# Cross-attention with ScalarE's row copies and normalisation, joined with an expert layer laid out in sets of 16 experts

### Which function is being tuned?

```python
def xattn(q, k, v, mask, Wq, bq, Wk, bk, Wv, bv, Wo, bo):      # 16 heads of 8
    qh, kh, vh = proj(q, Wq, bq), proj(k, Wk, bk), proj(v, Wv, bv)
    score = jnp.einsum('bhtd,bhsd->bhts', qh, kh) / math.sqrt(8)
    score = jnp.where(mask[:, None, :, :] == 0, jnp.float32(-60000.0), score)
    out = jnp.einsum('bhts,bhsd->bhtd', jax.nn.softmax(score, axis=-1), vh)
    return out.transpose(0, 2, 1, 3).reshape(B, -1, 128) @ Wo.T + bo

def ffn(x, gate_w, gate_bias, Wg, Wu, Wd, Sg, Su, Sd):          # x: (4096, 128)
    rw = route(x)         # (4096, 64): sigmoid scores, 4 of 8 groups, 8 of 64 experts, scaled
    expert_out = jax.vmap(lambda g, u, d: silu(x @ g.T) * (x @ u.T) @ d.T)(Wg, Wu, Wd)  # 64 x 88 rows
    routed = jnp.einsum('eth,te->th', expert_out, rw)
    return routed + silu(x @ Sg.T) * (x @ Su.T) @ Sd.T          # shared expert, 176 rows

x = x + xattn(layernorm(x), ctx, ctx, mask, ...)
x = x + ffn(layernorm(x), ...)
```

### Which lines change?

In the expert layer the weight rows are put in another order on the host: the 64 experts form 4 sets of 16, and a block of 128 rows holds 8 rows of each of the 16 experts of a set, so that the 11 blocks of a set have the same expert at the same place. One `expand` for each set then serves 11 blocks; ScalarE copies it from its bank to a tile in SBUF (`spread`), which `hidden` multiplies by in place of the bank. The loops over turns of 4 blocks are written out, a chunk being the loop's body.

In attention the copies of the row maxima and both normalisations go from VectorE to ScalarE (with a negated mean and a product on GpSimd for the shift); the context comes transposed from the host, so its transposes and the copy of them are gone; the stacked keys go through bank 6 in place of bank 0; and the 16 uses of bank 6 in a chunk stand in a new order, two for each unit, one ahead of `mask_and_max` and one behind it.

```diff
         USES = {
-            "inner": ["selq2", "wo", "xt", "ct", "selq3", "x2t", "gate", "q", "selq0", "k", "selq1", "v", "rwt"],
+            "inner": ["v", "selk1", "selq2", "wo", "xt", "selk2", "x2t", "gate", "selq3", "selk3", "q", "k", "selq0",
+                      "selk0", "selq1", "rwt"],
...
# SyncE, for the chunk after
-                sp.wait_ge(s_ct, c)
-                sp.dma_start(c_in[:, :, :], c_v[bass.ds(c, 1)].squeeze(0)).then_inc(s_c, 16)
+                sp.wait_ge(s_kp, c)
+                sp.wait_ge(s_vp, c)
+                sp.dma_start(cnt[:, :], c_v[bass.ds(c, 1)].squeeze(0)).then_inc(s_c, 16)
...
# ScalarE, attention
-            def copy_cnt(c, place=MAIN):
-                a.activation(cnt[:, :], place[0], ACT.Copy).then_inc(place[1], 1)
+            def normalise(dst, src, rstd_, shift_, signal):
+                for b in range(CB):
+                    ins = a.activation(dst[:, b, :], src(b), ACT.Identity, bias=shift_[:, b:b + 1],
+                                       scale=rstd_[:, b:b + 1])
+                ins.then_inc(signal, 1)
...
+            def copy_rows(c, u):
+                n = NU * c + u
+                p0 = 64 * (u % 2)
+                wait(act, s_mxt, n + 1)
+                wait(act, s_st, n - 1)
+                a.activation(max_rows[p0:p0 + 64, :], bank(7)[p0:p0 + 64, 0:T], ACT.Copy).then_inc(s_rows, 1)
...
             def chunk(c, prev, nxt):
                 for u in range(NU):
+                    copy_rows(c, u)
+                    if u == 0 and prev:
+                        copy_v(c)
+                    if u == 1:
+                        stack_q(c, 2)
...
                     exp(c, u)
...
+                    if u == 0:
+                        stack_k(c, 1)
+                    if u == 1 and nxt:
+                        norm_x(c + 1)
...
+                    if u == 2 and prev:
+                        norm_x2(c - 1)
...
# ScalarE, expert layer
+            def spread(c, q):
+                wait(act, s_rwe, NS * c + q + 1)
+                wait(act, s_h, (c - 1) * RB + RS + SB * (q + 1))
+                a.activation(w_x[:, q, :], bank(4 + q % 2), ACT.Copy).then_inc(s_wx, 1)
...
-                with act.Fori(0, RR // RU) as turn:
-                    turn_of_blocks(n + turn * RU + RS)
+                for r in range(RR):
+                    silu(n + (RS + r), r)
+                    high(n + (RS + r - 1), r + 1)
+                    if r % SB == 3 and r // SB + 1 < NS:
+                        spread(c, r // SB + 1)
...
# VectorE
-            def copy_rows(c, u):
-                n = NU * c + u
-                p0 = 64 * (u % 2)
-                wait(dve, s_mxt, n + 1)
-                wait(dve, s_st, n - 1)
-                v.tensor_copy(max_rows[p0:p0 + 64, :], bank(7)[p0:p0 + 64, 0:T]).then_inc(s_rows, 1)
...
                 for u in range(NU):
-                    copy_rows(c, u)
                     if u + 1 < NU:
                         row_max(c, u + 1)
...
-                    dve.wait_ge(s_rwe, routed + 1)
-                    v.tensor_tensor(h_f[:, k % 2, :], gu[:, k % 2, :], bank(4 + k % 2), ALU.mult).then_inc(s_h, 1)
+                    c, r = routed
+                    if r % SB == 0:
+                        wait(dve, s_wx, NS * c + r // SB + 1)
+                    v.tensor_tensor(h_f[:, k % 2, :], gu[:, k % 2, :], w_x[:, r // SB, :], ALU.mult).then_inc(s_h, 1)
...
# TensorE
-            def select_k(c, b, maxima):
+            def select_k(c, b, done, place=MAIN):
                 wait(pe, s_kl, c + 1)
-                wait(pe, s_max, maxima)
-                select(bank(0), b, (k_hi, k_lo), k_sel, s_ks)
+                wait(pe, place[1], done)
+                select(place[0], b, (k_hi, k_lo), k_sel, s_ks)
...
-            def expand(n, c, k, block):
-
-                wait(pe, s_h, n - 1)
-                t.matmul(bank(4 + k % 2), onehot_s[:, bass.ds(block * 128, 128)], rwt[:, bass.ds(c * CT, CT)],
+            def expand(c, q):
+
+                wait(pe, s_wx, NS * c + q - 1)
+                t.matmul(bank(4 + q % 2), onehot_s[:, q, :], rwt[:, bass.ds(c * CT, CT)],
                          start=True, stop=True).then_inc(s_rwe, 1)
...
-                        gate_and_up(n + r + (RS + k), c, k, r + k)
-                        expand(n + r + (RS + k), c, k, r + k)
-                        down(n + r + k, k, r + (k - RS))
...
+            def routed(c, r):
                 n = c * RB
-                gate_and_up(n + RS + k, c, k, k)
-                expand(n + RS + k, c, k, k)
-                if k == 0:
+                gate_and_up(n + (RS + r), c, r, r)
+                if r % SB == 2 and r // SB + 1 < NS:
+                    expand(c, r // SB + 1)
+                if r == 0:
                     wait(pe, s_yc, c)
-                down(n + k, k, RR + k if k < RS else k - RS, start=k == 0)
+                down(n + r, r, RR + r if r < RS else r - RS, start=r == 0)
...
# host
+    order = ((SE * q + k // SR) * EI + SR * i + k % SR).reshape(NE * EI)
```

More of the change, by code:

```diff
@@ L43 @@
 RU = 4
+SE = 16
+SR = 128 // SE
+SB = EI // SR
+NS = NE // SE
 CHAIN_FIRST, CHAIN_INNER = 4, 27
@@ L95, in build @@
         rwt = sb("rwt", [128, NC * CT], F16)
-        x_in, c_in = sb("x_in", [128, CB, D], F32), sb("c_in", [128, CB, D], F32)
+        w_x = sb("w_x", [128, NS, CT], F32)
+        x_in = sb("x_in", [128, CB, D], F32)
         m_in = sb("m_in", [128, CB, T], I32)
@@ L105, in build @@
         rstd, rstd2 = sb("rstd", [128, CB], F32), sb("rstd2", [128, CB], F32)
+        nmean, nmean2 = sb("nmean", [128, CB], F32), sb("nmean2", [128, CB], F32)
+        shift, shift2 = sb("shift", [128, CB], F32), sb("shift2", [128, CB], F32)
         spare_p, spare_v = sb("spare_p", [128, 8], F32), sb("spare_v", [128, 16], F32)
@@ L231, in tail @@
             return TAIL_USES.index(use)
-        def start(c):
-            return before(c, "selq2")
         def after(c, use):
@@ L313, in deviation @@
                 wait(pool, s_xn, c)
-                g.tensor_tensor(rstd[:, :], var[:, :], minus_half[:, :], ALU.pow).then_inc(s_rs, 1)
+                g.tensor_tensor(rstd[:, :], var[:, :], minus_half[:, :], ALU.pow).then_inc(s_rp, 1)
+                wait(pool, s_rp, c + 1)
+                g.tensor_tensor(shift[:, :], nmean[:, :], rstd[:, :], ALU.mult).then_inc(s_rs, 1)
             deviation(0)
@@ L366, in deviation2 @@
                 wait(pool, s_xn2, c)
-                g.tensor_tensor(rstd2[:, :], var2[:, :], minus_half[:, :], ALU.pow).then_inc(s_rs2, 1)
+                g.tensor_tensor(rstd2[:, :], var2[:, :], minus_half[:, :], ALU.pow).then_inc(s_rp2, 1)
+                wait(pool, s_rp2, c + 1)
+                g.tensor_tensor(shift2[:, :], nmean2[:, :], rstd2[:, :], ALU.mult).then_inc(s_rs2, 1)
             pool.wait_ge(s_m, 16)
@@ L388, in chunk @@
                         deviation(c + 1)
-                    if u == 4 and nxt:
+                    if u == 5 and nxt:
                         low_q(c + 1)
@@ L393, in chunk @@
                     if u == 1 and prev:
-                        v_spread(c, start(c))
+                        v_spread(c, after(c, "v"))
                     if u == 2 and prev:
@@ L453, in copy_xnt, with norm_x, norm_x2 @@
                 a.activation(xnt[:, :], place[0], ACT.Copy).then_inc(place[1], 1)
-            def copy_cnt(c, place=MAIN):
-                wait(act, s_ct, c + 1)
-                wait(act, s_kp, c)
-                wait(act, s_vp, c)
-                a.activation(cnt[:, :], place[0], ACT.Copy).then_inc(place[1], 1)
+            def normalise(dst, src, rstd_, shift_, signal):
[3 more added lines that the diff above has]
+                ins.then_inc(signal, 1)
+            def norm_x(c):
+                wait(act, s_rs, c + 1)
+                wait(act, s_xt, c)
+                normalise(xn, lambda b: x_in[:, b, :], rstd, shift, s_xn)
+            def norm_x2(c):
+                wait(act, s_rs2, c + 1)
+                wait(act, s_x2t, c)
+                normalise(xn2, lambda b: x2[:, bass.ds(c * CT + b * D, D)], rstd2, shift2, s_xn2)
+            def copy_rows(c, u):
[4 more added lines that the diff above has]
+                a.activation(max_rows[p0:p0 + 64, :], bank(7)[p0:p0 + 64, 0:T], ACT.Copy).then_inc(s_rows, 1)
             def copy_q(c, place=MAIN):
@@ L484, in stack_k @@
                 wait(act, s_sts, 2 * n - 2)
-                a.activation(k_st[:, b % 2, :, :].rearrange("p j t -> p (j t)"), bank(0), ACT.Copy).then_inc(s_kst, 1)
+                a.activation(k_st[:, b % 2, :, :].rearrange("p j t -> p (j t)"), place[0], ACT.Copy).then_inc(place[1], 1)
             def stack_q(c, b, place=MAIN):
@@ L533, in _ @@
             act.wait_ge(s_proj, 16 * 5)
-            copy_cnt(0, head("ct"))
-            copy_xnt(0, head("xt"))
             copy_k(0, head("k"))
             high_k(0, after("head", "k"))
+            norm_x(0)
+            copy_xnt(0, head("xt"))
             copy_q(0, head("q"))
```

(149 more changed lines are left out.)

47 lines of the change are left out of this document (18 added, 29 removed), and 6 rows, old and new, of the table USES.

### Where does the old version spend its time?

The page is one execution under the profiler, slowest core; times in us unless marked ns, Lnnn a source line. Parts: engine busy times, 40 slices in busy tenths (PEclk is TensorE's granted clock), DMA queues, the critical chain, the costliest instruction groups (busy, mean ns, idle before and its releaser), DMA issues.

```text
span 1205.7 us, 28981 instructions
## 1 busy us (share of the span) xinstructions
PE 1123.0 (93%) x8464; PEld 560.4 (46%) x8464; DVE 788.0 (65%) x1520; ACT 591.0 (49%) x1013; POOL 561.6 (47%) x545
## 2 busy tenths in 40 slices
PE   6988888888887899999999999999999999999998
PEld 3555555555564334444444444444444444444443
DVE  3467778677676786666666666666666666666665
ACT  3444544444433545555555555555555555555554
POOL 5144244243310455555555555555555555555554
PEclk8998999898897999999999999999999999999999
DMA  4011221121100000000000000000000000000000
GB/s 162 20 53 40 55 57 41 54 57 26 33 2 1 1 0 0 1 0 0 9 0 0 0 9 0 0 9 0 0 9 0 0 0 9 0 0 9 0 0 17
DMA packets 25705, 20.30 MB, mean 17 GB/s; under 512 B 2000, under 2 KB 25424, under 8 KB 25552
## 3 DMA queue, kind: packets, MB, share of 16 engines
q1 hardware_dynamic: 25680, 19.96, 5.7%
HBM read 17.86 MB, written 2.10 MB: 17 GB/s over the span
## 4 chain that ended last, share of the span: by engine, by line
PE 84%; DVE 9%; issue 4%; ACT 2%; POOL 1%; DVEq 0%; ACTq 0%; POOLq 0%
PE ps L1168 20%; PE ps L1170 19%; PE ps L1169 19%; PE ps L1041 6%; PE ps L1183 6%; PE ps L993 2%; PE ps L1020 2%; PE ps L1027 1%; PE ps L990 1%; DVE score L739 1%; PE ps L958 1%; DVE sum_r L708 1%; PE ps L1005 1%; PE ps L946 1%; PE ps L960 1%
## 5 line engine op out<-in xcount | busy, mean ns | idle before, releaser
L422 POOL TENSOR_TENSOR k_st<-p_s,q_st 128x512 f16<-128x512 f32 x368 | 426.7, 1160 | 403.2 <-ACT q_st L599 386.2
L594 ACT ACTIVATE p_s<-ps 128x512 f32<-128x512 f32 x368 | 219.7, 597 | 381.1 <-PE ps L1170 380.7
L860 DVE TENSOR_TENSOR p_s<-p_s,ps 128x512 f32<-128x512 f32 x368 | 253.0, 688 | 220.7 <-PE ps L1170 150.0
L1168 PE MATMUL ps<-x2t_hi,w_hi 128*128 (+1 forms) x736 | 279.9, 380 | 1.8 <-ACT rwt L528 1.2
L869 DVE TENSOR_TENSOR p_s<-p_s,ps 128x512 f32<-128x512 f32 x352 | 242.2, 688 | 60.1 <-DVE p_s L860 39.7
L1169 PE MATMUL ps<-x2t_lo,w_hi 128*128 (+1 forms) x736 | 279.2, 379 | 0.0
L1170 PE MATMUL ps<-x2t_hi,w_lo 128*128 (+1 forms) x736 | 279.2, 379 | 0.0
L599 ACT ACTIVATE q_st<-p_s 128x512 f16<-128x512 f32 x368 | 228.9, 622 | 11.0 <-DVE p_s L869 9.1
L1168 PE MATMUL ps<-q_st,w_hi 128*128 128x512 f16 x368 | 139.6, 379 | 7.5 <-POOL k_st L422 6.7
L1170 PE MATMUL ps<-q_st,w_lo 128*128 128x512 f16 x368 | 139.5, 379 | 0.0
L1169 PE MATMUL ps<-k_st,w_hi 128*128 128x512 f16 x368 | 139.5, 379 | 0.0
(11 more groups left out here) (128 smaller groups left out, 1087.0 us busy)
## 6 DMA issues: line engine op xcount, KB each, us to landing
w_in<-w_all_dram SPq DMA_DIRECT2D x48, 184.0 KB, 2.4
x_in<-x_dram SPq DMA_DIRECT2D x8, 256.0 KB, 3.3
c_in<-ctx_dram SPq DMA_DIRECT2D x8, 256.0 KB, 3.7
m_in<-mask_dram SPq DMA_DIRECT2D x8, 256.0 KB, 2.8
out_dram<-xn SPq DMA_DIRECT2D x8, 256.0 KB, 2.3
onehot_s<-onehot_dram SPq DMA_DIRECT2D x1, 1408.0 KB, 10.2
sel_s<-sel_dram SPq DMA_DIRECT2D x1, 512.0 KB, 7.2
cst<-consts_dram SPq DMA_DIRECT2D x1, 98.0 KB, 3.3
```

The costliest lines, as they stand in the source:

```text
L422: g.tensor_tensor(h_lo[:, k % 2, :], h_f[:, k % 2, :], h_hi[:, k % 2, :], ALU.subtract).then_inc(s_hl, 1)
L594: a.activation(sg[:, k % 2, :], bank(k % 2), ACT.Silu).then_inc(s_sg, 1)
L860: v.tensor_tensor(gu[:, k % 2, :], sg[:, k % 2, :], bank(2 + k % 2), ALU.mult).then_inc(s_gup, 1)
L1168: t.matmul(out, w_hi[:, w_at], a, start=start, stop=False)
```

### How fast was the old version?

| | |
|---|---|
| median of 3 runs | 1210.25 us (1203.51 to 1210.58) |
| the profiled execution's own time | 1207.5 us |
| its span | 1205.7 us, granted TensorE clock 0.976 |
| TensorE (PE) busy | 1123.0 us, 93% |
| VectorE (DVE) busy | 788.0 us, 65% |
| ScalarE (ACT) busy | 591.0 us, 49% |
| GpSimd (POOL) busy | 561.6 us, 47% |

### What was expected?

The prediction took TensorE to bound the expert layer, then a chain through GpSimd after the change. From 1210 us it took 34 for the expert layer and 33 for attention, giving 1143 us, between 1112 and 1176.

### Did it help?

The edit cost 3.5% of the run time.

The change makes the kernel slower: 1262.43 us (median of 4 runs, 1242.71 to 1264.59) against 1210.41 us (4 runs, 1203.51 to 1214.84) before. The ratio is 1.035, 95% interval 1.019 to 1.050. The ratio leaves out runs more than 1.5% above the fastest of their kernel, here two of the four after (1263.65 and 1264.59 us), so it is smaller than the ratio of the two medians. The slowdown is outside the noise, as the fastest run after (1242.71) is above the slowest before; its size is less certain. The profiled execution took 1263.65 us, with a span of 1261.7 us and a granted clock of 0.971, where before it was 0.976.

A forecast was written before the change was run, and what follows sets the result against it.

The forecast's parts named there:

- block of 2.05 us: Expert layer: a two-block chain of 4.1 us sets 2.05 us for one block, where nine matmuls need 1.94.
- the four ScalarE copies in a chunk: Expert layer: ScalarE's four copies in each chunk were claimed to fit in its idle time.
- strongest way to a slower kernel: ScalarE holds row copies, costing 40 us in attention; a slower GpSimd remainder eats the expert gain: about 1225 us.
- 320 matmuls 0.215 us apart: Expert layer: removed expansions, 40 of 44 in each of 8 chunks, giving 69 us if TensorE stayed the limit.
- chain of 4.1 us: Expert layer, two blocks: down to Silu 1.49 us, conversion 0.50, to remainder 0.84, remainder 1.16, hand-over about 0.12.
- hand-over to TensorE: Expert layer: step from GpSimd's remainder to the next down product, estimated at about 0.12 us.
- 33 us here: Attention: total gain counted, 25 us from row-maxima waits and 8 from context transposes and the keys' wait.
- 25 from TensorE's waits for the copied rows: Attention: ScalarE copies row maxima earlier; of 39 us of TensorE waiting, 25 us counted as gain.
- 8 from the context's transposes and the keys' wait on bank 0: Attention: 8 us of gain counted for the context's transposes and the keys' wait on bank 0 together.

### Why was the prediction wrong?

**The main cause.** The kernel lost time because the change gave VectorE's product with the routing weights a second operand in SBUF. In that form it and GpSimd's float16 remainder hardly run at the same time: the one that starts second is held until the first ends. The product's mean went from 688 to 1252 ns over 352 blocks, the remainder's from 1160 to 1267 ns. Both now hold up the path from one down product to the one two blocks later: ScalarE's conversion waited 62.2 us for the product (9.1 before), and the down product's first matmul 97.8 us for the remainder (6.7 before). The expert layer grew from 820 to 869 us. With the operand left in its bank (and so without ScalarE's copies), and everything else of the change in place, it took 772 us and the kernel 1164.6, 98 less than the median of the changed kernel and 4% less than the one before. With only that operand moved to SBUF in the kernel before, which leaves the routing weights out of the output, the expert layer took 898 us and the kernel 1282.9 (one run), 73 more than before. The Trainium skill says this in "SBUF — State Buffer", section "SBUF: two separate sides": a VectorE operation with two SBUF inputs and a GpSimd operation that reads SBUF lock a shared pair of ports, and whichever starts first keeps it for its whole instruction. The trace agrees in both orders: a product that began while a remainder ran ended 0.55 us after it with a duration of 1.51 us, and a remainder that began 0.16 us behind a product took up to 1.55 us in place of 1.16. The hold isn't quite whole: alone the product takes 0.69 us, so 0.14 us of it passed beside the remainder.

**The step that failed.** The prediction built its block of 2.05 us from durations of the kernel before: the remainder stands in it at 1.16 us, and the product with the routing weights, whose source the change moves, isn't in it at all. Of the move from `bank(4 + k % 2)` to `w_x` it counted only the four ScalarE copies in a chunk, and asked if these fit. The runs showed a product of 1.25 us and a remainder of 1.27 us in the mean, in the way of TensorE, and an expert layer that grew by 49 us where 34 less had been forecast. The prediction's strongest way to a slower kernel did name a slower remainder on GpSimd, but with no cause, for 1225 us at most, and it gave a slower kernel a chance of 0.02.

**The saving on TensorE.** The prediction said that 320 matmuls 0.215 us apart, 69 us, would not all come back, since a chain of Silu, conversion, remainder and down product over two blocks would take over at 2.05 us a block: 34 us. That mechanism shows once the product is out of the way, and the saving was undersized. With the routing weights read in the bank, 4 against 44 expansions in a chunk made the expert layer 772 and 818 us, so 46 us. The median distance from one down product to the next was 2.01 us. In a pair of blocks read step by step it was 1.985, and the down product's weights loaded 0.05 us behind the end of the remainder. The chain of 4.1 us took 3.97 there: the hand-over to TensorE was 0.06 or 0.07 us where 0.12 was put in, and the step from a conversion to its remainder 0.75 where 0.84 had been read from a single block. The changed kernel itself got none of this.

**Attention.** The prediction counted 33 us here: 25 from TensorE's waits for the copied rows, which it put at 39 us by stretching 19.2 us in 200 over some 410 us, and 8 from the context's transposes and the keys' wait on bank 0. Attention took 385.5 us before, and TensorE's waits for the rows from 45 us on came to 32.6. In the profiled executions of the changed kernel, and of the one with the operand left in its bank, attention took 392.5 and 391.3 us, so none of the 33 showed. The wait changed its name more than its size: the rows cost 16.1 us instead of 32.6 once ScalarE copied them, but the stacked keys' wait grew from 4.5 to 12.6 us, and 21.1 us of waits for other results of VectorE stood where there had been 2.1. All listed waits of TensorE from 45 to 385 us came to 58.4 us, 55.5 before. With the row copies alone put back on VectorE the kernel took 1272.3 us, 10 more than the median of the changed one, so this part of the change is a gain of about 10 us that the rest of the new order takes back. The price of a wait had been read as what its removal gives, without asking what was ready only a little later.

How much of this is the order stays open. The same new order took 375.0 us, at a granted clock of 0.95, in the kernel with an expansion for every block, and 391.3 us, at 0.92, with four in a chunk. The kernel before had 385.5 us at 0.93. So the order may be worth some 10 us of gain or cost 7, and why the clock differed between the two wasn't found. Which of its parts delays the keys, and what the context's transposes were worth, wasn't tried.

**The sum.** With the operand left in its bank the kernel's 1164.6 us lies within the predicted 1112 to 1176. That isn't the sum come true: the expert layer gave 48 us (820 to 772) where 34 had been counted, and attention none of its 33.

**What was ruled out.** The written-out loops and the new order of the expert rows together cost nothing: with them, but with an expansion for every block read in its bank, the expert layer took 818 us (820 before) and the kernel 1196.4. ScalarE's copies of the expansions aren't the cause either: the kernel before, with the operand moved and no such copies, lost 78 us in its expert layer.

### What carries over to other kernels?

When a diff moves an operand of a VectorE operation from PSUM to SBUF, and the other operand is in SBUF already, look at what GpSimd does at that time: if it reads SBUF too, count the two operations one after the other wherever they can meet. A value that is used many times can stay in its PSUM bank, which here meant that a bank was held longer and nothing was copied, and was worth 97 us of the expert layer. And before a wait is counted as a gain, ask what else on the same engine would have been ready only a little later.

### What did the runs show of the hardware?

- A 128x512 float32 product on VectorE takes the same from either place when GpSimd doesn't hold it: 691 ns at the least with both operands in SBUF, 686 to 690 ns with one in a bank. With both in SBUF and GpSimd's remainder in the same stage its median was 1510 ns in the changed kernel and 1422 ns in the kernel before with the moved operand.
- The hold is counted as busy time of the held engine. VectorE's share of busy time rose from 65% to 76% with 1408 instructions in place of 1520, and the page gives 1.5 us of waiting for GpSimd on that line; what shows it is the length of a single operation, 1510 ns for one of 691, beside its neighbour on the other engine's timeline.
- The held operation ended a fixed time behind the other: 0.54 to 0.56 us for the product (0.69 us when it isn't held) and 1.01 to 1.03 us for the remainder (1.16 us), in all 132 cases that the timeline of the changed kernel shows singly from 420 to 1240 us.
